# Second and fourth attention in 64-row tiles, two pairs behind the scores, value products of four heads in one piece

### What does this kernel compute?

```python
qm = _split_heads(q @ Wq.T + bq)          # 16 heads x 256 x 8
km = _split_heads(k @ Wk.T + bk)          # 16 heads x 512 x 8
vm = _split_heads(v @ Wv.T + bv)
scores = jnp.einsum('bnlh,bnph->bnlp', qm, km) / np.sqrt(HEAD_DIM).astype(np.float32)
scores = jnp.where(mask, scores, MASK_FILL)
attn = jax.nn.softmax(scores, axis=-1)
out = jnp.einsum('bnlp,bnph->bnlh', attn, vm)
return out @ Wo.T + bo
```

### Which lines change?

Weights of queries and keys are repeated four times in free columns of a tile (by GpSimd, once per turn of the loop), so that a 32-row block holds one head four times over and a 64-row half holds two heads. A pair is two heads of one group and 128 queries; its two score tiles contract 64 rows each, in different row halves of TensorE, into banks 0 and 1. GpSimd masks two heads with one instruction. Transposes run in row halves (64 queries each), two pairs behind the scores, into banks 2 to 5: VectorE copies the first 64 queries of both heads, ScalarE the second. The rows of `prob` in turn are six instead of four. All value products of four heads stand in one piece, and at the end the next stage's first matmuls stand ahead of the last output transposes. The biases of the fourth attention are loaded by 32 transfers instead of 8.

```diff
-        lane8 = sb("lane8", [P, 4])
+        lane32 = sb("lane32", [P, 2])
...
-        qst_m = sb("qst_m", [P, HEADS, S], F32R)
...
+        qst_m = sb("qst_m", [P, HALF, S], F32R)
+        probT_heads = sb("probT_heads", [P, HALF, CT, S])
...
+        w_four = {t: vals[:, n, :].rearrange("p (w h r) -> p w h r", w=2, h=HEADS) for t, n in (("a1", 3), ("a3", 4))}
...
+        prob6 = prob[:].rearrange("p u k -> p (u k)").rearrange("p (u k) -> p u k", k=S2)
...
             def attention(t, r, after):
...
-                def scores(u):
-                    h, qt = unit(t, u)
-
-                    pe.wait_ge(s[t + "_ev_dve"], since(t, r, "ev_dve") + (4 if u == 1 else 2 * (h // 4) + 2))
-                    pe.wait_ge(s[t + "_qm"], since(t, r, "qm") + h + 1)
-                    if u >= 2:
-                        pe.wait_ge(s[t + "_biased"], since(t, r, "biased") + u - 1)
-                    m = mm(ps[:, 2 * (u % 2), :], qst_m[:, h, P * qt:P * qt + P], kst[:, h // 4, :],
-                           start=True, stop=True)
-                    m.then_inc(s[t + "_scores"], 1)
+                def scores(p):
+                    c, qt = divmod(p, per)[0], p % NT
+                    h = 2 * c + p % per // NT
+                    pe.wait_ge(s[t + "_ev_dve"], since(t, r, "ev_dve") + max(4, 2 * c + 2))
+                    pe.wait_ge(s[t + "_qm"], since(t, r, "qm") + h + 1)
+                    if p >= 1:
+                        pe.wait_ge(s[t + "_biased"], since(t, r, "biased") + 2 * p)
+                    for j in range(2):
+                        d = slice(64 * j, 64 * j + 64)
+                        mm(ps[:, j, :], qst_m[d, h, P * qt:P * qt + P], kst[d, c, :], start=True, stop=True) \
+                            .then_inc(s[t + "_scores"], 1)
...
+                    for j in range(2):
+                        pe.wait_ge(s[t + "_exped"], since(t, r, "exped") + 2 * p + j + 1)
+                        for k in range(CT):
+                            for g in range(2):
+                                q, n = slice(64 * g, 64 * g + 64), 64 * (CT * j + k)
+                                m = tr(ps[:, 2 + 2 * (p % 2) + g, n:n + 64], prob6[q, (2 * p + j) % 6, P * k:P * k + P],
+                                       ident[q, q])
+                                if (j, k) == (1, CT - 1):
+                                    m.then_inc(s[t + "_turned"], 1)
...
+                for p in range(pairs + 2):
+                    if p < pairs:
+                        scores(p)
+                    if p >= 2:
+                        turn(p - 2)
+                    c, k = divmod(p - per - 2, per)
+                    if c >= 0 and k == 1:
+                        av_both(c, range(CT))
+                    if c >= 0 and k == 3:
+                        turn_out(c)
+                    if after and p == 9:
                         turn_x(*after)
...
                 nch = HEADS // hpc
+                av_both(nch - 1, range(CT))
+                begin(*after)
                 turn_out(nch - 1)
-                begin(*after)
```

and on VectorE (ScalarE has the like, with the copy ahead of its two exponentials):

```diff
+                for p in range(pairs + 2):
+                    if p < pairs:
+                        add_bias(2 * p)
+                        add_bias(2 * p + 1)
+                    if p >= 2:
+                        copy_turned(p - 2)
+                    c, k = divmod(p - per - 2, per)
+                    if c >= 0 and k == 3:
+                        normalize(c)
+                    if after and p == 4:
                         ready_spread(*after)
```

More of the change, by code:

```diff
@@ L115, in build @@
         with nc.sbuf_tensor("keysT", [P, HALF, KV0], F32) as keysT, \
-                nc.sbuf_tensor("qm", [P, HEADS, S], F32) as qm:
+                nc.sbuf_tensor("qm", [P, HEADS, S], F32) as qm, \
+                nc.sbuf_tensor("probT", [P, 24, P], F32) as probT:
             pass
@@ L119, in build @@
         qst = sb("qst", [P, 4, S], F32R)
-        qst_m = sb("qst_m", [P, HEADS, S], F32R)
-        probT_more = sb("probT_more", [P, HALF * KV0 - 4 * S2 - 4 * S]).ap().rearrange("p (s k q) -> p s k q", s=3, k=CT)
+        qst_m = sb("qst_m", [P, HALF, S], F32R)
+        probT_heads = sb("probT_heads", [P, HALF, CT, S])
         vals = sb("vals", [P, 6, 1024])
+        w_four = {t: vals[:, n, :].rearrange("p (w h r) -> p w h r", w=2, h=HEADS) for t, n in (("a1", 3), ("a3", 4))}
         vals_pad = vals[:, 0:2, :].rearrange("p a b -> p (a b)").rearrange("p (k h r) -> p k h r", k=CT, h=HEADS)
         prob = sb("prob", [P, 4, KV0])
-        probT = sb("probT", [P, 24, P])
-        probT_heads = probT[:].rearrange("p (s k t) q -> p s k (t q)", s=3, k=CT)
+        prob6 = prob[:].rearrange("p u k -> p (u k)").rearrange("p (u k) -> p u k", k=S2)
         negmax = sb("negmax", [P, HEADS * NT])
@@ L164, in build @@
         go = {e: sem("go_" + e) for e in ("pe", "act", "dve", "pool")}
-        names = ["bv_wide", "bv_out", "bo3", "stats", "rstd", "normed", "xT", "xnT", "x_done", "vals_zeroed",
+        names = ["bv_wide", "bv_out", "bo3", "stats", "rstd", "normed", "xT", "xnT", "x_done", "vals_zeroed", "four_times",
                  "big0_loaded", "big2_loaded", "big3_loaded", "dve_step", "pool_step", "stored", "ended"]
@@ L198, in turned_at, with pair_heads @@
             return u % (24 // n) * n
-        def turned_head(h):
-            return (probT_heads if h % 6 < 3 else probT_more)[:, h % 3]
+        def pair_heads(p):
+            h = 4 * (p // 4) + p % 4 // NT
+            return h, h + 2
         def turned_to(u, half):
@@ L207, in turned_to, with turned_pair @@
             return probT[:, turned_at(u):turned_at(u) + n, 64 * half:64 * half + 64]
-        def turned_unit(t, u):
-            h, qt = unit(t, u)
-            return turned_head(h)[:, :, P * qt:P * qt + P]
+        def turned_pair(p, half):
+            h, q = pair_heads(p)[0] % HALF, P * (p % NT) + 64 * half
+            return probT_heads[:, h:h + 3:2, :, q:q + 64]
         def contracted(t, u):
[L216 to L219, removed]
+            old = u - 24 // (KV0 // P)
             return old // ATT[t]["hpc"] + 1 if old >= 0 else 0
@@ L244, in since @@
                     return 1
-                if t != "a0" and name in ("turned", "pt_dve", "pt_act"):
-                    return units if name == "turned" else units // 2
+                if t != "a0" and name in ("scores", "turned", "pt_dve", "pt_act"):
+                    return units if name in ("scores", "turned") else units // 2
+                if t != "a0" and name == "qm":
+                    return HALF
                 return {"proj": nj, "ev_dve": (nj + 1) // 2, "ev_act": nj // 2, "qproj": HALF,
@@ L283, in stack_out @@
         def stack_out(g, keys):
-            return ps[:, (0, 2, 1, 3)[g], :] if keys else ps[:, 4 + g, 0:S]
-        def turned_bank(u):
-            return (4, 5, 1, 3)[u % 4]
+            return ps[:, g, :] if keys else ps[:, 4 + g, 0:S]
         def expert_groups(t):
@@ L309, in iteration_end @@
             eng.sem_clear(go[me])
-        N_EARLY, N_REST = 16 * 7, 16 * 46
+        N_EARLY, N_REST = 16 * 7, 16 * 70
         N_LOAD, N_BIG0, N_BIG = 16 * 10, 16 * 13, 16 * 4
@@ L366, in _ @@
                 for j, n in enumerate(("bq", "bk")):
-                    for k in range(4):
-                        rest(bqk3[32 * k:32 * k + 32, j, :], a["L3_xattn_" + n].rearrange("(g r) -> r g", r=32))
+                    by_head = a["L3_xattn_" + n].rearrange("(g h r) -> h r g", h=4, r=8)
+                    for h in range(4):
+                        for k in range(4):
+                            rest(bqk3[32 * h + 8 * k:32 * h + 8 * k + 8, j, :], by_head[h])
             rest(w_gate["f1"][:], a["L1_ffn_routing_WT"])
@@ L500, in _ @@
                         nc.gpsimd.memset(vals_pad[:, :, :, 8:9], 1.0).then_inc(s["vals_zeroed"], 1)
+                        pool.wait_ge(w_rest, N_REST)
+                        for a_t, row in (("a1", 3), ("a3", 4)):
+                            heads = wqkv[a_t][:, 0:2, :].rearrange("p w (h o r) -> p (w h) o r", o=1, r=8)
+                            nc.gpsimd.tensor_copy(vals[:, row, :].rearrange("p (h k r) -> p h k r", k=4, r=8),
+                                                  heads.broadcast_to([P, 2 * HEADS, 4, 8])).then_inc(s["four_times"], 1)
                     if t in ("a1", "a3"):
-                        for h in range(HEADS):
-                            pool.wait_ge(s[t + "_ev_dve"], since(t, r, "ev_dve") + 2 * (h // 4) + 2)
-                            nc.gpsimd.tensor_scalar(qst_m[:, h, :], qst[:, h // 4, :], lane8[:, h % 4:h % 4 + 1], 1.0,
+                        for h in range(HALF):
+                            pool.wait_ge(s[t + "_ev_dve"], since(t, r, "ev_dve") + 2 * (h // 2) + 2)
+                            nc.gpsimd.tensor_scalar(qst_m[:, h, :], qst[:, h // 2, :], lane32[:, h % 2:h % 2 + 1], 1.0,
                                                     ALU.mult, ALU.mult).then_inc(s[t + "_qm"], 1)
@@ L583, in stacked_projections @@
```

(126 more changed lines are left out.)

### Where does the old version spend its time?

One profiled execution on the slowest core, in us unless ns is written; L12 is line 12 of the kernel. 1 busy time (PEld: TensorE's weight loads), 2 busy tenths in 40 slices (PEclk: granted clock), 3 DMA queues, 4 the chain that ended last, 5 costly groups with the idle time before them and its releaser, 6 DMA issues. The chain is left out here.

```text
span 1284.4 us, 25509 instructions
## 1 busy us (share of the span) xinstructions
PE 1124.4 (88%) x9480; PEld 837.6 (65%) x9480; DVE 775.3 (60%) x2418; ACT 705.9 (55%) x1402; POOL 130.4 (10%) x241
## 2 busy tenths in 40 slices
PE   3989999999887997898959999989998879978988
PEld 1567577876455894557826666779655658844678
DVE  3586486668675437684236855866767653376842
ACT  1565476348663545675416645753667634466843
POOL 2000000020211202020000000000202112021100
PEclk9999999999998998999979999999998979989999
DMA  6400000030000003001040000000400000030010
GB/s 159 122 2 2 1 2 2 1 117 16 1 1 1 1 2 98 1 1 50 5 116 1 3 1 2 2 3 1 132 1 1 2 1 1 2 98 2 1 50 9
DMA packets 36204, 32.57 MB, mean 25 GB/s; under 512 B 6167, under 2 KB 28398, under 8 KB 35950
## 3 DMA queue, kind: packets, MB, share of 16 engines
q1 hardware_dynamic: 36078, 30.88, 8.2%
HBM read 30.35 MB, written 0.52 MB: 24 GB/s over the span
## 5 line engine op out<-in xcount | busy, mean ns | idle before, releaser
L1003 ACT ACTIVATE prob<-prob,negmax 128x512 f32<-128x512 f32 x256 | 179.7, 721 | 36.1 <-DVE negmax L1311 35.0
L1311 DVE CUSTOM_DVE_ANT_0 prob<-ps,bias 128x512 f32<-128x512 f32 x256 | 171.2, 684 | 31.1 <-PE ps L705 27.7
L718 PE MATMUL ps<-ident,prob 128*128 128x128 f32 x1024 | 155.1, 276 | 2.9 <-ACT prob L1003 2.8
L844 PEld LDWEIGHTS ps<-big,keysT 128*128 128x128 f32 x1184 | 144.6, 192 | 8.2 <-DVE keysT L1514 4.4
L844 PE MATMUL ps<-big,keysT 128*128 128x128 f32 x1184 | 146.6, 276 | 2.8 <-DVE keysT L1514 2.7
L1230 DVE CUSTOM_DVE_ANT_0 prob<-ps,bias 128x768 f32<-128x768 f32 x128 | 121.2, 951 | 42.5 <-PE ps L622 42.2
L705 PE MATMUL ps<-kst,qst_m 128*128 128x512 f32 x256 | 122.8, 485 | 23.6 <-DVE negmax L1311 19.5
L718 PEld LDWEIGHTS ps<-ident,prob 128*128 128x128 f32 x1024 | 127.0, 142 | 22.5 <-ACT prob L1003 6.0
L1100 ACT ACTIVATE keysT<-ps,bup_f 128x256 f32<-128x256 f32 x244 | 102.3, 477 | 57.9 <-PE ps L820 57.6
L951 ACT ACTIVATE prob<-prob,negmax 128x768 f32<-128x768 f32 x128 | 120.0, 937 | 13.2 <-DVE negmax L1230 7.2
L820 PE MATMUL ps<-xnT,big 128*128 128x256 f32 x448 | 107.3, 384 | 5.0 <-ACT keysT L1100 5.0
(11 more groups left out here) (191 smaller groups left out, 1692.4 us busy)
## 6 DMA issues: line engine op xcount, KB each, us to landing
big<-in_L_ffn_We_dram SPq DMA_DIRECT2D x4, 1024.0 KB, 7.5
big<-in_L_ffn_W_dram SPq DMA_DIRECT2D x4, 1024.0 KB, 8.0
big<-in_L_ffn_We_dram SPq DMA_DIRECT2D x16, 128.0 KB, 4.8
big<-in_L_ffn_rw_dram SPq DMA_DIRECT2D x2, 1024.0 KB, 5.3
big<-in_L_ffn_sw_dram SPq DMA_DIRECT2D x4, 512.0 KB, 8.2
tok<-in_ctx_dram SPq DMA_DIRECT2D x6, 256.0 KB, 3.2
ctxT<-in_ctxT_dram SPq DMA_DIRECT2D x6, 256.0 KB, 3.8
wkv<-in_L_xattn_Wkv_dram SPq DMA_DIRECT2D x1, 1024.0 KB, 7.7
```

What stands on the lines that cost most here:

```text
L718: m = tr(ps[:, turned_bank(u), P * k:P * k + P], prob[:, u % 4, P * k:P * k + P], ident[:])
L844: m = mm(ps[:, 4 + n % 2, P * k:P * k + P], hT[:, u % 8 // 2, u % 2, P * k:P * k + P], w, start=(c == 0), stop=(c == nch - 1))
L1003: f(p, p, ACT.Exp, bias=negmax[:, u:u + 1], scale=-1.0).then_inc(s[t + "_exped"], 1)
L1311: v.tensor_tensor_reduce(out=prob[:, u % 4, 0:nk], in0=sc, in1=bias, scale=-scale, scalar=NEVER, op0=ALU.add, op1=ALU.min, accum_out=negma ...
```

### How fast was the old version?

| what | value |
| --- | --- |
| time, median of 3 runs | 1286.43 us (1281.38 to 1287.77) |
| profiled execution, its own time | 1286.15 us |
| span of that execution | 1284.4 us |
| granted TensorE clock, mean | 0.968 of full speed |
| TensorE matmul busy | 1124.4 us (88%) |
| VectorE busy | 775.3 us (60%) |
| ScalarE busy | 705.9 us (55%) |
| GpSimd busy | 130.4 us (10%) |
| score matmuls of the two attentions, L705 | 256 of 485 ns |
| their bias and minimum on VectorE, L1311 | 256 of 684 ns |
| their exponential on ScalarE, L1003 | 256 of 721 ns |
| their transposes on TensorE, L718 | 1024 of 276 ns |

### Did it help?

Change in run time: +3.7%.

The changed kernel takes 1334.66 us (median of 4 runs, 1328.12 to 1337.14) against 1285.76 us for the kernel before: a ratio of 1.0372, with a 95% interval of 1.033 to 1.0413. It is 3.7% slower, where 0.5% faster was forecast.

A forecast was written before the change was run, and what follows sets the result against it. TensorE was taken to bound the middle of each attention, VectorE close behind and capping the gain. About 0.4 us gained three times, less 0.4 lost, nets 0.8 us per attention, 6 in all: 1280 us, range 1264 to 1297.

The forecast's parts named there:

- TensorE bounds four heads before: Middle of second and fourth attention: TensorE busy 9.07 to 9.09 of 9.5 to 9.6 us, VectorE 8.40 and 7.98.
- Two scores of 64 rows side by side cost about one: Scores of a pair of heads: two 64-row tiles side by side need about one tile's 0.47 us.
- Sixteen half transposes cost about 0.5 us: Transposes of a pair: 16 half ones take about 0.5 us, against 0.44 us for one tile's four before.
- The 3.5 us of TensorE work saved per four heads: Scores and transposes in the attentions: the change removes about 3.5 us of TensorE work per four heads.
- One piece of products makes VectorE idle for 0.9 us: Between two pairs' scores: TensorE needs 2.94 us, VectorE has work for 2.0; four heads take 8.9 to 9.3 us.
- The loss at the end of an attention, 0.4 us: Attention's end: last products wait behind two more pairs, next stage's projections precede last output transposes; about 0.4 us lost.
- the 1.2 us forecast: Gain in the middle of an attention, before the loss at its end: about 0.4 us, three times per attention.
- the gain that was forecast: Second and fourth attention: net 0.8 us per attention, 6 us in all; over 0.5% faster given chance 0.47.
- The way named to the slower side: VectorE's next-stage work adds fully to VectorE's chain: 1.5 us per attention, giving 1298 us; any slower result had chance 0.20.

### Why was the prediction wrong?

The main cause: TensorE's granted clock fell. In the eight runs of the second and the fourth attention it was 0.96 to 1.00 before and 0.76 to 0.82 after, and they took 402.7 us instead of 360.7. With useless transposes added on TensorE, and every wait and all other work kept, the clock was 1.00 in all eight, they took 362.6 us, and the kernel 1287.6 us instead of 1334.7. So 40.1 of the 42.0 us lost there came with the clock, and were given back with it. A second change to the kernel points the same way: with the 128 x 128 transposes put back, which is more work for TensorE, the clock in the attentions was 0.90 to 0.96 and the kernel took 1324.7 us, 10 less than the changed one.

The step that failed: the prediction took TensorE's durations from rows of before, at full clock, and subtracted work from them as if the clock were given. Before, TensorE was busy for 9.1 of the 9.5 us of four heads. The change made VectorE the bound and let TensorE wait for two minima before each pair of scores. In the first 5 us of the last attention it worked for 1.0 us of each 2.5, and then the clock fell to half; two scores took 0.80 us instead of 0.50, a pair 2.26 instead of 1.99. The clock came back within a piece of value products that kept TensorE busy without a pause, and fell again behind a stretch in which TensorE worked for 0.83 us of 2.5.

The Trainium skill, in the page "TensorE: Matmul & The Clock Gate", section "Part 1: The HAM clock gate (the "warmup" mystery)", says that "the default state is throttled, and activity releases the throttle", between 1.2 and 2.4 GHz. In the last attention the trace agrees: the clock fell to 0.50 while TensorE waited in each pair and rose to 1.00 within an unbroken piece. Elsewhere it agrees less: in a stretch that holds the third attention TensorE was busy for 18.45 of 22 us with the clock at 0.53 in the mean, and there the measurement counts. The section "A second HAM failure mode: psum-queue depth-cycling" of that page tells of a loop whose clock swings because TensorE idles briefly and often between groups of matmuls. The trace agrees: in the last attention the clock swings between 0.50 and 1.00, with idle times of 0.6 to 1.5 us per pair.

Point by point, the rest of the prediction:

- TensorE bounds four heads before, VectorE comes next: right. At full clock the changed loop is bounded by VectorE and its waits.
- Two scores of 64 rows side by side cost about one: right at full clock, 0.50 us for two.
- Sixteen half transposes cost about 0.5 us: somewhat low, 0.65 us from the first start to the last end at full clock, and 1.08 at the low one. (The 3.5 us of TensorE work saved per four heads are 3.4 by the prediction's own terms.) Both slips are small beside the loss.
- One piece of products makes VectorE idle for 0.9 us, four heads take 8.9 to 9.3: right at full clock (0.55 and 0.90 us of idle time, and 8.94 us, with useless transposes added). At the low clock the first piece cost 2.01 us. With the products in two pieces the attentions took 17.7 us less at a clock of 0.76 to 0.82. So the one piece is a second cost, and a large one while the clock is low; the 17.7 and the 40.1 us overlap and don't add up.
- The loss at the end of an attention, 0.4 us, was sized too small: it was 2.2. At full clock (useless transposes added) the time from first to last scores fell from 35.5 to 33.5 us in the mean, more than the 1.2 us forecast; but from the last scores to the end of the last products it rose from 5.0 to 7.0, and from there to the end of the output product from 4.6 to 4.8. The third piece of products and two more pairs of transposes and copies stand in that tail. So even at full clock gain and loss cancel, and the gain that was forecast doesn't come: 1287.6 us, 0.3% more than the kernel before, not 0.5% less.
- The way named to the slower side, VectorE's work for the next stage added to the chain, is not what made it slower: that work is the same with the useless transposes added, and the loss is gone there.

What stays open: why the stretch between the second and the fourth attention, which has the same work in all kernels, takes anything from 108.4 us (useless transposes added) to 116.3 us (products in two pieces). It goes with the clock of the third attention and mixture in it: 0.99 where the stretch took 109.2 us, 0.93 at 111.5 and 0.87 at 116.2. What decides between these was not traced.

### What carries over to other kernels?

Work taken off TensorE can cost time where another engine then bounds the loop and leaves TensorE waiting in every turn: here its clock halved, and what was left of its work then stretched the chain that everything waits for. Ahead of such a change, add up how busy TensorE will be in each turn and price its part of the chain at both clocks. To test for it, fill the pauses with useless work that no one waits for, and look whether the granted clock and the time come back; and count the tail of a deeper pipeline (here 2 us per attention) beside the gain in its middle.

### What did the hardware show unexpectedly?

- Useless transposes, 528 matmul instructions of 0.27 us each (median), made the kernel 47 us faster: 1287.63 against 1334.66 us.
- The clock fell without any long pause: the longest idle time of TensorE between the first scores and the fall at 1238 us was 1.49 us. With useless transposes added TensorE had a pause of 1.59 us in the last attention, and the clock stayed at 1.00: the longest pause alone doesn't tell the two kernels apart.
- The low clock also shows in stages whose work is the same as before. Windows of the changed kernel, in the third attention and the third mixture:

```profile
418.00:440.00 22.00, 18.45 (x57) 13.64 (x58) 10.06 (x48) 7.80 (x18) 3.15 (x5) 0.53 0.00 0
440.00:460.00 20.00, 19.16 (x131) 17.59 (x130) 7.34 (x37) 8.77 (x23) 3.28 (x4) 1.00 0.00 1
```

In the first of them TensorE was busy for 18.45 of 22 us and yet at 0.53. In the kernel before, the 22 us that begin at the same matmuls had 1.00, and TensorE got through 107 matmuls in them instead of 57. Whether the change brought this on is not shown: on the second turn of the outer loop the two kernels have the same clock, 0.93, in these stages.
